# Layer 1's edge coefficients in PSUM instead of SBUF, with TensorE's scatter of a pair of lots moved one pair later

**Profiler page.** How to read it: one execution, slowest core, us unless ns; L and a number is a source line. 1 busy time by engine, 2 the same in 40 slices (tenths; PEclk the granted TensorE clock), 3 DMA queues, 4 the chain that set the end, 5 groups by cost and what they waited for, 6 DMA issues and landing times.

```text
span 9164.5 us, 66415 instructions
## 1 busy us (share of the span) xinstructions
PE 2077.0 (23%) x13526; PEld 1922.7 (21%) x13527; DVE 4900.0 (53%) x6705; ACT 2423.4 (26%) x6476; POOL 6817.3 (74%) x6608
## 2 busy tenths in 40 slices
PE   0000000005666666666664000000003000000003
PEld 0000000004566666666664000000002000000002
DVE  5553444447677777777776443433436333333335
ACT  1000000002677777777774000000000000000000
POOL 6777777774788888888886777777774777777775
PEclk6555555557555555555555555555556555555556
DMA  5222222222677777777775222222221222222222
GB/s 125 79 79 79 79 79 84 81 78 101 218 221 220 221 219 222 221 220 221 222 221 145 63 68 63 66 65 63 68 64 51 64 63 66 66 63 68 63 68 52
DMA packets 598260, 1048.70 MB, mean 114 GB/s; under 512 B 139038, under 2 KB 281259, under 8 KB 595020
## 3 DMA queue, kind: packets, MB, share of 16 engines
q0 software_dynamic: 291296, 549.59, 23.9%
q1 hardware_dynamic: 306923, 498.63, 15.5%
HBM read 694.25 MB, written 356.69 MB: 115 GB/s over the span
## 4 chain that ended last, share of the span: by engine, by line
POOL 68%; issue 25%; DVE 2%; PE 2%; DMA 1%; POOLq 0%; ACT 0%; SPq 0%; ACTq 0%; DVEq 0%
POOL lanes L693 48%; POOL arena L693 19%; POOL lanes L683 1%; PE ps L1572 1%; PE ps L1549 1%; DVE arena L1320 0%; PE ps L1625 0%; DMA lanes<-table,idx 0%; DVE arena L1316 0%; POOL arena L661 0%; PE ps L1620 0%; DVE arena L1205 0%; PE ps L1561 0%; DVE h L1054 0%; DVE arena L1198 0%
## 5 line engine op out<-in xcount | busy, mean ns | idle before, releaser
L693 POOL DMA_INDIRECT lanes<-table,idx x4692 | 4502.8, 960 | 1546.3 <-issue 1429.9
L693 POOL DMA_INDIRECT arena<-table,idx x1664 | 2076.6, 1248 | 517.1 <-issue 510.9
L1200 DVE TENSOR_TENSOR ps<-arena,ps 128x384 f32<-128x384 f32 (+1 forms) x1176 | 663.0, 564 | 1197.1 <-ACT ps L830 1197.1
L770 ACT COPY idx<-src_rows 128x16 int32 (+1 forms) x294 | 59.0, 203 | 3641.5 <-DMA lanes<-table,idx 3636.4
L1531 PE MATMUL ps<-lanes 128*128 128x32 f32 x3328 | 791.4, 402 | 892.2 <-DVE lanes L1434 892.2
L1549 PE MATMUL ps<-arena,next_onehot 128*128 128x512 f32 (+1 forms) x168 | 70.8, 584 | 4007.8 <-DVE arena L1303 4007.7
L1671 PE MATMUL ps<-t,arena 128*128 x3328 | 956.1, 402 | 0.0
L1531 PEld LDWEIGHTS ps<-lanes 128*128 128x128 f32 x3328 | 750.2, 330 | 919.4 <-issue 919.4
L1549 PEld LDWEIGHTS ps<-arena,next_onehot 128*128 128x128 f32 x168 | 32.5, 204 | 4046.1 <-DVE arena L1303 4008.4
L1671 PEld LDWEIGHTS ps<-t,arena 128*128 128x128 f32 x3328 | 858.8, 318 | 0.1
L1205 DVE TENSOR_TENSOR arena<-arena,ps 128x512 f32<-128x512 f32 (+1 forms) x1176 | 821.6, 699 | 62.7 <-DVE ps L1200 2.8
(11 more groups left out here) (227 smaller groups left out, 3493.1 us busy)
## 6 DMA issues: line engine op xcount, KB each, us to landing
running_sums<-arena SPq DMA_DIRECT2D x194, 1024.0 KB, 4.5
arena<-step_rows SPq DMA_DIRECT2D x416, 256.0 KB, 4.3
running_sums<-arena SPq DMA_DIRECT2D x97, 1088.0 KB, 4.8
lanes<-table,idx POOLq DMA_INDIRECT x4692, 2.4
arena<-table,idx POOLq DMA_INDIRECT x1664, 4.3
table<-arena SPq DMA_DIRECT2D x24, 1088.0 KB
lanes<-in_edge_attr SPq DMA_DIRECT2D x49, 256.0 KB, 3.2
lanes<-in_edge_attr SPq DMA_DIRECT2D x48, 192.0 KB, 2.5
```

Of the source, the lines that this page charges most:

```text
L693: pool.indirect_dma_start(out=into, out_offset=None, in_=tableD[l], in_offset=bass.IndirectOffsetOnAxis(ap=index, axis=0)).then_inc(there, 16)
L1200: tt(new_[:, :, :, w:KEEP * w], by_pairs(prev[:, :, 0:(KEEP - 1) * w]), per_run(l, k, 1, u, KEEP - 1), ALU.mult).then_inc(link[u], 1)
```

**Starting point.**

- time of the profiled execution / its span: 9166.3 us / 9164.5 us
- busy over the span: POOL 6817.3 us (74%), DVE 4900.0 us (53%), ACT 2423.4 us (26%), PE 2077.0 us (23%)
- chain of waits that ended last: POOL 68%, issue 25%
- 2400 to 4700 us, inside layer 1's edges: busy: POOL 1846.53, DVE 1813.12, ACT 1675.89, PE 1506.00 us
- the same stretch: granted clock 0.50, DMA share 0.75, 221 GB/s
- layer 1's gathers, issue to landing: median 4.3 us

**Reference program.**

```python
def _L1_gnn_ref(h, weight, w_comp, self_loop_weight, A1_w, A1_b, A2_w, A2_b, rel_emb, src, dst, etype):
    x = h[src]
    y = h[dst]
    c = w_comp[etype]                                   # 16 coefficients of an edge
    xb = jnp.einsum('ei,bio->ebo', x, weight)
    msg = jnp.einsum('eb,ebo->eo', c, xb)
    x_hat = x @ A1_w.T + A1_b
    y_hat = y @ A2_w.T + A2_b + rel_emb[etype]
    a = jnp.tanh(jax.nn.relu(jnp.sum(x_hat * y_hat, axis=-1) / scale))
    a = jnp.where(a > GAMMA, a, jnp.zeros_like(a))
    nei = jax.ops.segment_sum(a[:, None] * msg, dst, num_segments=N)
    ...
    return jax.nn.relu(h_new)                           # nei + curr, where a node has an edge
```

**Modification.**

`coef` moves from SBUF to the free end of the PSUM bank that also holds the last columns of the accumulator `acc`. TensorE no longer scatters a lot as its messages are ready: it waits for the products of the following pair and then scatters both lots of the pair before. VectorE makes a pair's coefficients just ahead of its products, once the scatters of that pair's last turn are done. The window offsets are loaded into TensorE's registers in groups of eight, once for the edge terms and once for the scatters.

```diff
@@ -260,7 +260,6 @@
         off = region(HB * 2 * P).rearrange("p (u a e) -> p u a e", u=HB, a=2)
         yc = region(LOTS * HB * YC).rearrange("p (h u f) -> p h u f", h=LOTS, u=HB)
         yprod = region(2 * HB * D).rearrange("p (u f) -> p u f", f=D)
-        coef = region(LOTS * HB * BASES).rearrange("p (h u b) -> p h u b", h=LOTS, u=HB)
         score = region(LOTS * HB)
         att = region(LOTS * HB)
         away = region(HB * P).rearrange("p (u n) -> p u n", u=HB)
@@ -275,6 +274,7 @@
         acc = ps[:, 0:FEAT]
         W7 = 7 * BANK
         SRC7 = W7 + P
+        coef = ps[:, FEAT:FEAT + LOTS * HB * BASES].rearrange("p (h u b) -> p h u b", h=LOTS, u=HB)
         ps7 = ps[:, 7 * BANK:7 * BANK + HB * YC].rearrange("p (u f) -> p u f", u=HB)
 
         masks = ps[:, 4 * BANK:4 * BANK + 2 * 2 * SUB * UB].rearrange("p (g a s u) -> p g a s u", g=2, a=2, s=SUB)
@@ -1417,6 +1417,8 @@
 
 
                 dve.wait_ge(att_ready[p], i + 1)
+                for k in (2 * p, 2 * p + 1):
+                    dve.wait_ge(mm_done[k], i + 1)
                 w = slice(2 * p * HB, (2 * p + 2) * HB)
                 nc.vector.scalar_tensor_tensor(pair(p, coef), att[:, w].unsqueeze(2).to_broadcast([P, 2 * HB, BASES]),
                                                0.0, pair(p, yc)[:, :, 0:BASES], ALU.max, ALU.mult
@@ -1438,6 +1440,7 @@
                     ahead = after(i, k, 2, end)
                     if ahead:
                         ahead = (ahead[0], ahead[1] // 2)
+                    coefficients(i, k // 2)
                     dve.wait_ge(coef_ready[k // 2], i + 2)
                     products(i, k)
                     products(i, k + 1)
@@ -1445,13 +1448,10 @@
                         score_terms(*ahead)
                         score_sum(*ahead)
                     messages(i, k)
-                    if ahead:
-                        coefficients(*ahead)
                     messages(i, k + 1)
 
             score_terms(0, 0, first=True)
             score_sum(0, 0)
-            coefficients(0, 0)
             with dve.Fori(0, NARROW - 1) as i:
                 body1(i, False)
             body1(NARROW - 1, True)
@@ -1673,20 +1673,34 @@
                 last.then_inc(yc_done[k], 1)
 
             yf = tf
-            def body1(i, end):
-                w = windows(i * BODY, BODY if end else BODY + LOTS * HB)
-                for k in range(LOTS):
-                    if after(i, k, LOTS, end):
-                        edge_terms(*after(i, k, LOTS, end), w[(k + LOTS) * HB:], i * LOTS + (k + LOTS + 1))
+            PAIR = 2 * HB
+
+            def scatter_pair(i, p):
+
+                w = windows(i * BODY + p * PAIR, PAIR)
+                for k in (2 * p, 2 * p + 1):
                     pe.wait_ge(onehot_ready[k], i + 1)
-                    scatter1(i, k, w[k * HB:])
+                    scatter1(i, k, w[k % 2 * HB:])
+
+            def body1(i, first, end):
+                for p in range(LOTS // 2):
+                    if not end:
+                        w = windows((i + 1) * BODY + p * PAIR, PAIR)
+                        edge_terms(i + 1, 2 * p, w, i * LOTS + (2 * p + LOTS + 1))
+                    if p or not first:
+                        pe.wait_ge(row_used[2 * p + 1], i + 2)
+                        scatter_pair(i if p else i - 1, 1 - p)
+                    if not end:
+                        edge_terms(i + 1, 2 * p + 1, w[HB:], i * LOTS + (2 * p + LOTS + 2))
 
             w = windows(0, LOTS * HB)
             for k in range(LOTS):
                 edge_terms(0, k, w[k * HB:], k + 1)
-            with pe.Fori(0, NARROW - 1) as i:
-                body1(i, False)
-            body1(NARROW - 1, True)
+            body1(0, True, False)
+            with pe.Fori(1, NARROW - 1) as i:
+                body1(i, False, False)
+            body1(NARROW - 1, False, True)
+            scatter_pair(NARROW - 1, 1)
             linear(2, 1, 1, 2)
             linear(3, 2, 2, 3)
```

**Estimate beforehand.** Layer 1 was taken as bound by GpSimd's gathers, then by the buffer loop: 10.7 us a pair plus 0.1 allowed, 10.8 us. Saving 1.65 x 208 = 343 us gives 9147 - 343 = 8804, predicted as 8805 us, range 8690 to 8970.

**After the run.** The kernel now needs 2.7% less time.

The changed kernel takes 8900.91 us (8899.24 to 8911.89 us in four executions) beside 9150.28 us for the kernel before: 0.9728 of it, 95% interval 0.9711 to 0.9745, or 249 us less. The profiled execution has a span of 8910.1 us.

A forecast was written before the change was run, and what follows sets the result against it.

The forecast's parts named there:

- Bound before: GpSimd: Layer 1: GpSimd issues gathers back to back, 1251 ns plus 0.31 us issue each, 12.5 us a pair of lots.
- The stall goes, at the same product length: Layer 1, coefficients in PSUM: a gather costs 0.95 + 0.30 us, a pair 10.0 us, 2.5 us less; products keep their length.
- Not all arrives, as the loop through the buffers takes over: Layer 1: one set of buffers goes round in two pairs, so a pair takes 10.7 us rather than 10.0.
- The sum of the loop, 21.4 us for two pairs: Product 2.3, seven gathers 8.8, landing 4.3, score 0.9, two reductions 4.6, coefficients and semaphores 0.5 us.
- the 0.5 us set aside for coefficients and semaphores: Last term of the 21.4 us buffer loop in layer 1, covering VectorE's coefficients and the semaphores.
- the allowance of 0.1 us: Added to the loop's 10.7 us a pair, after noting TensorE's register loads and busy ScalarE; gives 10.8 us.
- TensorE's later scatter fits beside score and reductions: Two scatters of 1.9 us start as products end and run beside score and reductions, 5.5 us, unless TensorE comes late.
- The forecast's way to a slower kernel: Register loads and edge terms push scatters past the reductions: over 13 us a pair, near 9,270 us; slower had chance 0.06.
- The DMA engines fit: Layer 1: DMA share, 0.75 before, rises to 0.87 and stays under the loop's 10.7 us a pair.

**Why the prediction was right, and which term was too small.**

The forecast was 8805 us, in a range of 8690 to 8970; it took 8901 us. The main cause of the gain is that GpSimd's gathers are no longer held up while VectorE multiplies. With both of the product's operands in SBUF a gather of layer 1 took 1252 ns in the mean: a quarter of them, the 320 of 1283 that began inside a product, took 1.9 to 3.1 us, and each ended 0.8 us after that product. With the coefficients in PSUM the mean is 950 ns, and the 535 gathers that began inside a product took no longer than the rest. With the coefficients put back into SBUF and everything else left as changed, the kernel took 9315 us, 1.4% more than the kernel before, where the changed one takes 2.7% less: the place of the coefficients alone is worth 4.1%. The Trainium skill states the rule behind it (SBUF — State Buffer, "Who interferes with whom"): a VectorE instruction with two SBUF inputs contends with a GpSimd instruction that reads SBUF; one with at most one SBUF input, outside the 2-port perf modes, doesn't. The trace agrees, with 1252 against 950 ns.

**Bound before: GpSimd.** Right. It had no wait but its own issue, 0.31 us a gather. The buffers' loop didn't set the pace: with VectorE's score moved between its two reductions, which takes one reduction of 2.2 us out of the loop, the kernel before still took 1.002 of its time.

**The stall goes, at the same product length.** Right: 0.95 us foretold and 950 ns measured, and 2.28 us a product before and after.

**Not all arrives, as the loop through the buffers takes over.** The loop is product, gathers, landing, score, two reductions, coefficients and again the product, once in two pairs. Right, and it is what decides how much arrives. GpSimd's eight gathers would allow 10.0 us a pair; 11.22 us were measured. GpSimd then waits 1.28 us a pair for VectorE's first product, and VectorE waits 1.2 us a pair for a landing. In the changed kernel the same move of the score takes one reduction out of the loop and no work away, and the time fell from 0.9728 to 0.9533 of the kernel before (8760 us beside 9181), with 10.42 us a pair.

**The sum of the loop, 21.4 us for two pairs.** This is the step that was off: it measured 22.45 us. The landing of the eighth gather was taken as the median of all gathers, 4.3 us; VectorE could start its score only 4.94 us after the eighth one began, which itself landed 4.7 us after its start, in the kernel before too. The passing of the buffer from VectorE's product to GpSimd had no term of its own; it takes 0.79 us from the product's end to the first gather's start, and the 0.5 us set aside for coefficients and semaphores covered little of it. Of the other terms the two reductions and the score were slightly long (4.38 instead of 4.6 us, 0.80 instead of 0.9), coefficients and start of the product took 0.32 us, and the seven gathers were slightly short (8.92 instead of 8.8). With the allowance of 0.1 us the forecast was 10.8 us a pair; 0.42 us more on 208 pairs is 87 us, nearly all of the 96 us missed. That the landing counts at half its length a pair was shown by gathers of half the bytes: 1.52 us less from the eighth gather to the score gave 0.74 us less a pair.

**TensorE's later scatter fits beside score and reductions.** Right for the changed kernel: the scatter ended 2.0 us ahead of the coefficients that wait for it. The forecast's way to a slower kernel (scatters past the reductions, over 13 us a pair) didn't come about; its terms, 4.5 + 3 + 3.8 + 0.4 + 1.5, add up to 13.2 us and so to about 9,300 us, not 9,270. But the new order isn't free in itself. With the coefficients in SBUF, TensorE's half of the order alone made the kernel 1.55% slower, and VectorE's half alone changed it by 0.1%, within its noise. So of the 4.1% that the place of the coefficients gives, the kernel nets 2.7%, counted from the kernel before. With the coefficients in SBUF the cost shows as an uneven rhythm, pairs of 9.8 and 16.4 us by turns: three held gathers fall into one turn of the loop, and two pairs take 26.3 us. In the changed kernel, where no gather is held, pairs take mostly 10.5 and 11.8 us. Whether the order costs anything there stays open: the counterpart, coefficients in PSUM with the old order, was not tried. The Trainium skill (PSUM — Partial Sum Buffer, "PSUM bank collisions raise a hardware error") says that TensorE and VectorE cannot access one bank in the same partitions at the same time. The accumulator that the scatters write takes seven of the eight banks and the edge terms the eighth, so with the coefficients in PSUM the scatters have to be kept apart from the products. No run here shows a collision.

**The DMA engines fit.** Right: share 0.81 and 245 GB/s in the changed kernel, and 264 GB/s at a share of 0.85 when the loop was shorter.

**What to carry to other kernels.**

When a stall is taken out of the busiest engine, write down the loop that its buffers go round, from use to refill to use, with every hand-over and the landing of the last transfer of a burst rather than the median of all; the new pace is the longer of that loop, shared by the pairs in it, and the engine's work. Where such a loop paces a kernel, an operation moved out from between a landing and the release of its buffer saves time though it saves no work: here 2.0% for the order of two operations, which was worth nothing while GpSimd set the pace. Gathers issued by GpSimd beside VectorE's operations are to be read by their minimum, median and maximum, not by their mean alone: the mean of 1252 ns stood for a median of 949 and a longest of 3091.

**What the runs showed of the hardware.**

- A product of 128 x 2048 values lasts 2.28 us with its second operand in SBUF and 2.28 us with it in PSUM (broadcast over 32 outputs).
- A gather by indirect DMA takes GpSimd 0.94 to 0.95 us beside VectorE's reductions, which read one operand from SBUF. One that begins inside a product of two SBUF operands is held until that product ends and takes 1.9 to 3.1 us: all 320 of them in 2000 us of the kernel before ended 0.81 to 0.84 us after the product. The 106 that began just ahead of a product and ran on beside it took 0.94 to 0.95 us.
- The product isn't lengthened by them: 2.27 to 2.32 us in that stretch.
- The same section of the Trainium skill infers that descriptor generation isn't stalled by such a product, as it needs the write interface and the product takes only the read interface. Here the gather as a whole is held. Whether that is its making of descriptors or its reading of the indices, which lie in SBUF, no run separates.
- From the end of VectorE's product to the start of the gather that it releases it is 0.79 us where GpSimd was waiting for it.
- Gathers of 2,176 bytes a row land in 4.1 us and those of 1,088 bytes in 3.0 us (medians); GpSimd's own time for one, 946 ns, doesn't change.
